# Twelve sublayers on two streams: work divided into phases per stream, turns unrolled, three-bank evictions in L2Ffn

### Which function is being tuned?

```python
x = x + _L0_attn_ref(_layernorm(x), ...)                  # gated recurrence
x = x + _L0_xattn_ref(_layernorm(x), ctx_1024, ...)       # cross attention, 8 heads of 64, context normed
x = x + _L0_ffn_ref(_layernorm(x), ...)                   # 8 experts with a capacity
x = x + _L1_attn_ref(_layernorm(x), ...)                  # below
x = x + _L1_xattn_ref(_layernorm(x), ctx_1024, ctx_1024, ...)   # mLSTM cell
x = x + _L1_ffn_ref(_layernorm(x), ...)                   # one ternary matrix
x = x + _L2_attn_ref(_layernorm(x), ...)                  # latent attention
x = x + _L2_xattn_ref(_layernorm(x), ctx_1024, mask_BxS2_ik0, ...)  # 16 heads of 8, masked
x = x + _L2_ffn_ref(_layernorm(x), ...)                   # 8 experts, below
x = x + _L3_attn_ref(_layernorm(x), ...)                  # 16 heads of 8, rotary
x = x + _L3_xattn_ref(_layernorm(x), ctx_1024, ctx_1024, mask_BxS2_ik1, ...)
x = x + _L3_ffn_ref(_layernorm(x), ...)                   # 8 experts, one matrix each

# L1_attn: a recurrence with a data-dependent decay
x1 = tanh(tanh(x_lerp @ xl_w1.T) @ xl_w2.T + xl_b2)
w = tanh(w_in @ w_w1.T) @ w_w2.T + w_b
wd = exp(-exp(w))
def step(S, xs):
    r_t, k_t, v_t, w_t = xs
    o_t = einsum('bhk,bhkv->bhv', r_t, S) + sum(r_t * bonus * k_t, -1) * v_t
    S = S * w_t[..., None] + k_t[..., None] * v_t[..., None, :]
    return S, o_t
o = (groupnorm(o) * gn_weight + gn_bias) * silu(g)

# L2_ffn: every expert on every token, the two best weighted
for e in range(8):
    h = silu(xe @ w1[e].T) * (xe @ w3[e].T)       # 352 wide
    y = y + where(m, h @ w2[e].T, 0.0)
```

### What does the change do?

Each program becomes one of a single stream and a single turn, written as a generator that yields at the end of a phase; every sublayer has a fixed number of phases. A phase holds several steps. `alternate` puts together, for each engine, phase i of stream 0, then phase i of stream 1 (`LAG` is 0). The four turns are written out, semaphores are counted on and never cleared, and loads of a next turn are issued by SyncE's program as buffers come free. L2Ffn computes the three parts of an expert's hidden layer in three banks, and one Silu and one product read all three at once; the gate and up weights are padded from 352 to 384 columns. L0Ffn computes its experts for each stream by itself. Since other phases may stand between, the programs return to ScalarE's table of logarithm and exponential after each Tanh, Sigmoid and Silu phase of each stream. The diff, cut to its core:

```diff
+LAG = 0
+
+def alternate(stream_programs, phases):
+    for i in range(phases + LAG):
+        if i < phases:
+            next(stream_programs[0])
+        if i >= LAG:
+            next(stream_programs[1])
...
-        with nc.Fori(0, turns) as turn:
-            with nc.Block() as block:
...
-                @block.vector
-                def _(eng):
-                    for u in each_sublayer(eng):
-                        u.dve_program(eng)
...
-            for q in k.sems + [next_in] + ctok_in + mask_in + moe_in:
-                nc.sync.sem_clear(q)
-            nc.all_engine_barrier()
-        nc.sync.wait_ge(x_free, 32)
+        both = lambda eng, program: alternate([stream(eng, s, program) for s in S], phases)
+        with nc.Block() as block:
...
+            @block.vector
+            def _(eng):
+                both(eng, lambda u: u.dve_program(eng))
...
 class L0Attn(Sub):
...
+        eng.wait_ge(u.pe.sem, u.pe.at("a"))
+        eng.activation(k.b("t4", s), k.psum[s][1][:], ACT.Sigmoid).then_inc(u.act.sem, u.act.one("sig"))
         log_and_exp_table(eng)
+        yield
...
 class L1Attn(Sub):
...
+        eng.wait_ge(u.pe.sem, u.pe.at("w1"))
+        eng.activation(k.b("t4", s, slice(0, 32)), k.psum[s][2][0:32, :], ACT.Tanh).then_inc(u.act.sem, u.act.one("w1"))
+        log_and_exp_table(eng)
+        yield
+        eng.wait_ge(u.pe.sem, u.pe.at("x0"))
+        eng.activation(k.b("t5", s), k.psum[s][0][:], ACT.Tanh, bias=k.weight("l1a_b2")).then_inc(u.act.sem, u.act.one("x1"))
+        eng.wait_ge(u.pe.sem, u.pe.at("x0e"))
+        eng.activation(k.b("t6", s, slice(0, 32)), k.psum[s][1][0:32, :], ACT.Tanh, ...)
+        log_and_exp_table(eng)
+        yield
...
+        eng.activation(k.b("t4", s, slice(0, 64)), k.psum[s][3][0:64, :], ACT.Tanh).then_inc(u.act.sem, u.act.one("ww1"))
+        log_and_exp_table(eng)
+        yield
...
+        eng.activation(k.b("t11", s), k.psum[s][3][:], ACT.Silu).then_inc(u.act.sem, u.act.one("silu"))
+        log_and_exp_table(eng)
+        yield
...
         for j in range(self.PAIRS):
             w = f"t{4 + j % 2}"
-            for s in S:
-                eng.wait_ge(u.pe.sem, u.pe.at(f"vb{j}", s))
-                if j >= 2:
-                    eng.wait_ge(u.pe.sem, u.pe.at(f"os{j - 2}", s))
-                eng.tensor_tensor(k.b(w, s), k.b("t13", s), k.psum[s][j % 2][:], ALU.mult).then_inc(u.dve.sem, u.dve.one(f"kv{j}", s))
-            for s in S:
-                eng.wait_ge(u.dve.sem, u.dve.at(f"kv{j}", s))
-                eng.tensor_tensor_scan(k.b(w, s), k.b("t12", s), k.b(w, s), 0.0, ALU.mult, ALU.add)\
-                   .then_inc(u.dve.sem, u.dve.one(f"scan{j}", s))
-            for s in S:
-                eng.wait_ge(u.dve.sem, u.dve.at(f"scan{j}", s))
-                eng.tensor_tensor(k.b(w, s), k.b(w, s), k.b("t3", s), ALU.mult).then_inc(u.dve.sem, u.dve.one(f"rt{j}", s))
+            eng.wait_ge(u.pe.sem, u.pe.at(f"vb{j}"))
+            if j >= 2:
+                eng.wait_ge(u.pe.sem, u.pe.at(f"os{j - 2}"))
+            eng.tensor_tensor(k.b(w, s), k.b("t13", s), k.psum[s][j % 2][:], ALU.mult).then_inc(u.dve.sem, u.dve.one(f"kv{j}"))
+            eng.wait_ge(u.dve.sem, u.dve.at(f"kv{j}"))
+            eng.tensor_tensor_scan(k.b(w, s), k.b("t12", s), k.b(w, s), 0.0, ALU.mult, ALU.add)\
+               .then_inc(u.dve.sem, u.dve.one(f"scan{j}"))
+            eng.wait_ge(u.dve.sem, u.dve.at(f"scan{j}"))
+            eng.tensor_tensor(k.b(w, s), k.b(w, s), k.b("t3", s), ALU.mult).then_inc(u.dve.sem, u.dve.one(f"rt{j}"))
+            yield
...
 class L2Ffn(Sub):
...
+    def pe_product(self, eng, name, e):
+        k, u, s = self.k, self, self.s
+        if name == "v":
+            eng.wait_ge(u.act.sem, u.act.at(f"silu{e}"))
+        elif e:
+            eng.wait_ge(u.dve.sem, u.dve.at(f"hid{e - 1}"))
+        for c in range(self.TILES):
+            at = (e * self.TILES + c) * 128
+            mm = eng.matmul(k.psum[s][c][:], k.weight("l2f_w1" if name == "u" else "l2f_w3")[:, at:at + 128], k.b("h", s),
+                            start=True, stop=True)
+        mm.then_inc(u.pe.sem, u.pe.one(f"{name}{e}"))
...
+        for e in range(8):
+            self.pe_product(eng, "u", e)
+            yield
+            if e:
+                self.pe_down(eng, e - 1)
+            yield
+            self.pe_product(eng, "v", e)
+            yield
...
+            eng.activation(k.wide(s, 6, 3), self.products(), ACT.Silu).then_inc(u.act.sem, u.act.one(f"silu{e}"))
+            log_and_exp_table(eng)
+            yield
+            yield
+            yield
...
+        eng.tensor_tensor(k.wide(s, 9, 3), k.wide(s, 6, 3), self.products(), ALU.mult)\
+           .then_inc(u.dve.sem, u.dve.one(f"hid{e}"))
```

More of the change, by code:

```diff
@@ L36, with __init__, at, one @@
 class Steps:
[L40 to L51, removed]
+    def __init__(self, sem, names, turn):
+        self.sem, self.done, self.order = sem, 0, names
+        self.number = {step: turn * len(names) + k + 1 for k, step in enumerate(names)}
+        assert len(self.number) == len(names)
+    def at(self, name):
+        return self.number[name]
+    def one(self, name):
+        assert self.order[self.done] == name, (name, self.order[self.done])
         self.done += 1
@@ new lines, with output_ready, __init__, input_ready @@
+class Load:
+    def output_ready(self, eng):
+        pass
+class CtxNorm(Sub):
+    PHASES = 0
+    def __init__(self, core, prev, s, turn):
+        super().__init__(core, prev, s, turn)
+        self.pe = self.steps("ctx_pe", Norm.PE)
+        self.act = self.steps("ctx_act", Norm.ACT)
+        self.dve = self.steps("ctx_dve", Norm.DVE)
+        self.norm = Norm(core, self, src="c", out="cn", banks=(2, 3), work="t9")
+    def input_ready(self, eng):
+        self.prev.output_ready(eng)
+        eng.wait_ge(self.k.c_in[self.s], 16 * (self.turn + 1))
+    def output_ready(self, eng):
+        self.prev.output_ready(eng)
+    def pe_program(self, eng):
+        yield from idle(0)
+    act_program = dve_program = pe_program
@@ L319, in dve_program @@
[L319 to L327, removed]
-               .then_inc(u.dve.sem, u.dve.one("scan", s))
@@ L500, in values, with pe_out @@
+    def pe_out(self, eng, hh):
+        k, u, s = self.k, self, self.s
+        first = 4 * hh
+        eng.wait_ge(u.act.sem, u.act.at(f"outs{first + 3}"))
+        for p in range(4):
+            at = (first + p) * 128
+            mm = eng.matmul(k.psum[s][0][:], k.weight("l0x_wo")[:, at:at + 128], k.b(f"t{5 + p}", s),
+                            start=p == 0, stop=p == 3)
+        mm.then_inc(u.pe.sem, u.pe.one(f"wo{hh}"))
     def values(self, s, j):
@@ L664 @@
+        yield
+    def pool_program(self, eng):
+        k, u, s = self.k, self, self.s
+        u.input_ready(eng)
+        eng.tensor_scalar(k.b("t4", s), k.b("cn", s), k.weight("l0x_ln_c_w"), k.weight("l0x_ln_c_b"),
+                          ALU.mult, ALU.add).then_inc(u.gps.sem, u.gps.one("ctxa"))
+        yield from idle(self.PHASES)
 class Gate:
@@ new lines, in pe @@
+        k, u, s = self.k, self.sub, self.sub.s
+        eng.wait_ge(u.dve.sem, u.dve.at("h"))
+        for t in range(NT):
+            mm = eng.matmul(k.psum[s][3][:, t * 8:t * 8 + 8], k.b("h", s)[:, t * 128:(t + 1) * 128],
+                            k.weight(self.weight), start=True, stop=True)
+        mm.then_inc(u.pe.sem, u.pe.one("logit"))
+    def act(self, eng):
+        u = self.sub
+        eng.wait_ge(u.dve.sem, u.dve.at("gsub"))
+        eng.activation(self.g(0), self.g(0), ACT.Exp).then_inc(u.act.sem, u.act.one("gexp"))
@@ new lines, in pe_down @@
+    def pe_down(self, eng, e):
+        k, u, s = self.k, self, self.s
+        eng.wait_ge(u.act.sem, u.act.at(f"relu{e}"))
+        if e >= 2:
+            eng.wait_ge(u.dve.sem, u.dve.at(f"y{e - 2}"))
+        for c in range(self.HID):
+            mm = eng.matmul(k.psum[s][2 + e % 2][:, 0:80],
+                            k.weight("l0f_w2")[:, (e * 4 + c) * 128:(e * 4 + c + 1) * 128],
+                            self.hidden(e)[:, c * 80:(c + 1) * 80], start=c == 0, stop=c == self.HID - 1)
+        mm.then_inc(u.pe.sem, u.pe.one(f"down{e}"))
@@ new lines, in pe_program @@
+        for t in range(NT):
+            mm = eng.transpose(k.psum[s][0][:, t * 128:(t + 1) * 128], k.b("h", s)[:, t * 128:(t + 1) * 128], k.const("ident"))
+        mm.then_inc(u.pe.sem, u.pe.one("htok"))
+        yield
+        yield
+        yield
+        eng.wait_ge(u.dve.sem, u.dve.at("gboth"))
+        eng.matmul(k.psum[s][3][:, 0:32], k.const("earlier"), self.gate.g(7), start=True, stop=True)\
+           .then_inc(u.pe.sem, u.pe.one("rank"))
+        yield
+        eng.wait_ge(u.dve.sem, u.dve.at("gated"))
@@ new lines, in pe_program @@
+        for t in range(NT):
+            mm = eng.transpose(k.psum[s][1][0:80, t * 128:(t + 1) * 128], k.b("t5", s)[:, t * 80:(t + 1) * 80], k.const("ident"))
+        mm.then_inc(u.pe.sem, u.pe.one("gt"))
```

(208 more changed lines are left out.)

3204 lines of the change are left out of this document (1574 added, 1630 removed).

### What does the profiler show before the change?

How to read it: one execution, slowest core, us unless ns; L and a number is a source line. 1 busy time by engine, 2 the same in 40 slices (tenths; PEclk the granted TensorE clock), 3 DMA queues, 4 the chain that set the end, 5 groups by cost and what they waited for, 6 DMA issues and landing times. The chain is left out here.

```text
span 3116.7 us, 50928 instructions
## 1 busy us (share of the span) xinstructions
PE 2642.2 (85%) x21402; PEld 1576.6 (51%) x21402; DVE 1600.6 (51%) x3671; ACT 1016.4 (33%) x1885; POOL 148.1 (5%) x116
## 2 busy tenths in 40 slices
PE   6988778999798877899878887789987887779998
PEld 2653345556455334565645533456564553346655
DVE  3328646446333854635633385463563339446355
ACT  3331244224333124422333313442234330344232
POOL 0000201010000020101000002010100000210010
PEclk9988877998797977899889797789888979787988
DMA  4010000000201000000020100000002010000000
GB/s 180 2 58 0 1 2 1 1 1 15 83 2 58 1 1 2 1 1 1 15 83 2 58 0 1 2 1 1 1 18 80 1 58 0 1 2 1 1 1 21
DMA packets 17303, 58.97 MB, mean 19 GB/s; under 512 B 9632, under 2 KB 9760, under 8 KB 15648
## 3 DMA queue, kind: packets, MB, share of 16 engines
q1 hardware_dynamic: 16912, 53.27, 4.9%
q10 hardware_dynamic: 144, 2.22, 0.2%
HBM read 53.38 MB, written 2.10 MB: 18 GB/s over the span
## 5 line engine op out<-in xcount | busy, mean ns | idle before, releaser
L2165 PE MATMUL psum<-h,moe_weights 128*128 128x512 f32 (+1 forms) x768 | 346.2, 609 | 0.0
L2211 DVE TENSOR_TENSOR tmp<-tmp,psum 128x512 f32<-128x512 f32 (+1 forms) x192 | 131.5, 685 | 286.2 <-PE psum L2165 283.7
L2165 PEld LDWEIGHTS psum<-h,moe_weights 128*128 128x128 f32 (+1 forms) x768 | 141.0, 187 | 181.9 <-issue 174.4
L2187 ACT ACTIVATE tmp<-psum 128x512 f32<-128x512 f32 (+1 forms) x192 | 114.3, 595 | 363.4 <-PE psum L2165 357.3
L1974 PE MATMUL psum<-tmp,consts 128*128 128x512 f32 x256 | 135.1, 653 | 64.5 <-DVE tmp L2079 64.5
L2146 PEld LDWEIGHTS psum<-moe_weights,tmp 128*128 128x128 f32 (+1 forms) x1536 | 176.2, 191 | 16.8 <-issue 13.4
L2146 PE MATMUL psum<-moe_weights,tmp 128*128 128x128 f32 (+1 forms) x1536 | 177.1, 275 | 0.0
L2075 DVE TENSOR_TENSOR_SCAN tmp<-tmp 128x512 f32<-128x512 f32 x128 | 149.3, 1207 | 0.0
L188 PE MATMUL psum<-x,consts 128*128 128x512 f32 x176 | 120.0, 809 | 32.0 <-DVE x L337 19.6
L213 ACT ACTIVATE tmp<-psum 128x512 f32<-128x512 f32 x104 | 62.1, 597 | 258.2 <-PE psum L188 258.2
L202 DVE TENSOR_TENSOR h<-psum,tmp 128x512 f32<-128x512 f32 x72 | 49.8, 692 | 175.7 <-ACT tmp L222 175.7
(11 more groups left out here) (368 smaller groups left out, 4759.8 us busy)
## 6 DMA issues: line engine op xcount, KB each, us to landing
moe_weights<-moe_d SPq DMA_DIRECT2D x4, 4356.0 KB, 12.8
moe_weights<-moe_d SPq DMA_DIRECT2D x4, 4120.0 KB, 14.8
tmp<-x_t SPq DMA_DIRECT2D x10, 256.0 KB, 2.7
c<-ctx_t SPq DMA_DIRECT2D x10, 256.0 KB, 2.7
weights<-weights_d SPq DMA_DIRECT2D x1, 2243.0 KB, 17.7
weights<-weights_d ACTq DMA_DIRECT2D x1, 2164.0 KB, 11.4
ctok<-ctx_tok SPq DMA_DIRECT2D x8, 256.0 KB, 10.8
fill<-mask SPq DMA_DIRECT2D x32, 64.0 KB, 8.9
```

Source lines behind the costliest of these rows:

```text
L2165: eng.matmul(k.psum[s][bank][0:m, :], k.weight(w)[:, e * 352 + c * 128:e * 352 + c * 128 + m], k.b("h", s), start=True, stop=True).then_in ...
L2187: eng.activation(k.b(f"t{7 + i % 2}", s, rows), k.psum[s][0][rows, :], ACT.Silu)\
L2211: eng.tensor_tensor(self.hidden(s, i, rows), k.b(f"t{7 + i % 2}", s, rows), k.psum[s][1][rows, :], ALU.mult).then_inc(u.dve.sem, u.dve.one ...
```

### How long did it take before?

| | before |
|---|---|
| median of 3 runs | 3131.42 us |
| profiled execution, its own time | 3118.37 us |
| span of the profile | 3116.7 us |
| mean granted TensorE clock | 0.867 |
| TensorE matmul busy | 2642.2 us (85%) |
| VectorE busy | 1600.6 us (51%) |
| ScalarE busy | 1016.4 us (33%) |
| GpSimd busy | 148.1 us (5%) |
| instructions | 50928 |

### What happened to the run time?

New time over old: 1.0757, so slower.

| | before | after |
|---|---|---|
| median | 3135.58 us (4 runs, 3117.15 to 3141.97) | 3370.5 us (4 runs, 3363.1 to 3374.62) |
| ratio to before | | 1.0757, 95% interval 1.0706 to 1.0808 |
| span of the profile | 3116.7 us | 3370.0 us |
| mean granted TensorE clock | 0.867 | 0.818 |

The account below looks back on a forecast made before the run. The prediction took TensorE, busy 658.75 of 767.00 us in the last turn, to bound most stages, and VectorE to bound L1Attn's loop. It summed 3131 - 25 + 35 + 30 - 15 = 3156 us, between 3080 and 3215.

Parts of the forecast that it names:

- its likeliest side: Whole kernel: slower had chance 0.40, within 1% 0.35, faster 0.25.
- The gaps between turns, -25 us: Between turns: three idle gaps of TensorE, 8.50 us each, from clearing semaphores and the barrier, go; about -25 us.
- L1Attn's loop, +35 us: L1Attn's 16-step loop, bound by VectorE: lost overlap and added waiting cost 0.56 us a step, 64 steps, about +35 us.
- The loads of ScalarE's table, +30 us: L1Attn, L0Attn and L2Ffn's first expert: three exposed places, 2.56 us each, over 4 turns, about +30 us.
- The gain from the coarser order, -15 us: Elsewhere: TensorE should serve stream 0 while VectorE works on stream 1; allowed -15 us.
- Nothing from L2Ffn's three-bank evictions: L2Ffn, TensorE busy 136.00 of 138.20 us: matmul columns almost unchanged, so no gain beyond other engines' spare time.
- The prediction's strongest way to a faster kernel: TensorE's idle 108 us a turn: a fifth regained, 86 us instead of 15, gives about 3085 us; faster had chance 0.25.

### Why was the prediction wrong?

The prediction said 3156 us, slower by 25 us; the kernel takes 3370.5, slower by 235. Slower was its likeliest side, but the larger part of the loss was in no term of its sum. The sign came out by luck: without the three losses that it did not foresee (141 us in L0Ffn, 92 in the loops of 16 heads, 37 ahead of L1Attn's loop) the two timelines, which differ by 255 us, would have the changed kernel ahead by 15.

**The main cause is L0Ffn, and it was not in the sum.** The diff lets L0Ffn compute its eight experts for each stream by itself: 256 passes of 80 columns in a turn where there were 128 of 160. A pass is one MATMUL of the trace; a float32 matmul here leaves two. The prediction gave this stage no term and no reason for leaving it out, neither for the doubled passes nor for the clock that they would be granted: that is the step that failed. The stage grew from 198.3 to 339.5 us over the four turns, 141 of the 255 us that the two timelines differ by. With the old kernel's matmuls alone cut into halves of 80 columns, that kernel went from 3133.1 to 3273.46 us, and its L0Ffn to 334.4. With the changed kernel's matmuls widened to 128 columns, the changed kernel fell from 3370.5 to 3277.2, though it then computed 60% more columns there, and L0Ffn fell to 235.9. The loops say why. One pass of 160 columns took about 0.15 us at the full clock (16 passes in 2.34 us), one of 80 columns takes 0.21 us at the lower one (8 passes in 1.71 us):

```profile
2507.98 2.34 PE L829 MATMUL psum<-tmp,moe_weights 128*128 128x160 f32 x16
```

```profile
2691.15 1.92 PE L864 MATMUL psum<-tmp,moe_weights 128*128 128x80 f32 x8
2692.86 1.91 PE L853 MATMUL psum<-tmp,moe_weights 128*128 128x80 f32 x8
```

The granted clock is 0.50, or 1.2 GHz, through the changed loop, while TensorE is busy in every microsecond of it (window, busy, clock):

```profile
2688.00:2694.00 6.00, 6.00 (x30) 0.50 0.00 0
...
2718.00:2724.00 6.00, 6.00 (x30) 0.50 0.00 0
```

In the kernel before it starts at 0.50 too and reaches 1.00 within the loop, and so it does with 128 columns. Of the 141 us, the widened kernel gets 104 back, at the full clock, so about three quarters are the clock; some 38 us stay with twice the number of passes. These two runs show that the width of the passes decides here which clock the loop gets; why it does, they do not show. Halving the columns does not halve a pass even at one clock: 16 passes of 160 columns took 4.40 us at the lower clock before the rise, 0.275 each, against 0.21 for 80 columns, and in the widened kernel a pass of 128 also took 0.21 as long as the clock was 0.50. The Trainium skill, page "TensorE: Matmul & The Clock Gate", section "LDWEIGHTS (loading the stationary operand)", says that a weight load's time goes by the columns of the weights. Every pass here loads weights of 128 columns, however narrow its moving operand, and the traces agree in that 80 and 128 columns took the same 0.21 us; that the load is what sets this time is not shown by itself.

**The gaps between turns, -25 us, were about right.** Between two turns TensorE had stood idle for 8.50 us at the loop's barrier. Without it, L0Attn, which held the gap, fell by 27.6 us over the turns. No run put the barrier back alone.

**L1Attn's loop, +35 us, was right, but only half of the stage.** The prediction expected that VectorE would lose the overlap of the two streams' instructions there. One step of one stream takes 2.58 us, so 32 of them 82.6 us, where 16 steps of both streams took 16 x 4.63 = 74.1: +8.5 us a turn, 34 in all. The stage lost 70.9. Nearly all of the rest lies ahead of the loop: the loop's first product on VectorE came 45 us after the start of the stage in the last turn and comes after 54.5 now. TensorE is at the clock of 0.50 there for some 33 us, with matmuls of 512 columns and no idle time, where the kernel before was at it for about 20 us (windows of 10 us, the changed kernel, then the one before):

```profile
2755.00:2765.00 10.00, 10.00 (x16) 0.50 0.16 70
...
2775.00:2785.00 10.00, 10.00 (x11) 0.50 0.00 0
```

```profile
2540.00:2550.00 10.00, 10.00 (x20) 0.67 0.19 80
2550.00:2560.00 10.00, 10.00 (x16) 0.50 0.01 2
2560.00:2570.00 10.00, 10.00 (x19) 0.83 0.00 0
```

That this wait ahead of the loop comes from the clock is read from the trace; no run has undone it. It isn't carried over from L0Ffn's low clock just before: with L0Ffn's matmuls widened L1Attn still took 603.2 us over the four turns (603.9 without), and in the old kernel with them cut in two it took 534.7 (533.0).

**The loads of ScalarE's table, +30 us, were false.** The changed kernel returns to the table of logarithm and exponential after each phase that uses another one, and the prediction counted two of four such places in L1Attn and one more elsewhere as exposed. With nearly all returns of the table taken out, ScalarE did 208.4 us less and the kernel took 3369.1 us, as with them. The Trainium skill, page "ScalarE: Activation LUTs", section "What ACT_TABLE_LOAD costs", gives about 1283 ns for a load, and the trace agrees, with a mean of 1283 ns. The price of a load was right; that it lay on the path was not, as far as the spread of the runs, about 10 us, can tell.

**The gain from the coarser order, -15 us, was too small, and it held in some stages only.** L0Xattn, L1Xattn with L1Ffn, and L2Attn became shorter by 15, 8 and 26 us; no run shows that it was the order that did it. But beyond L1Attn's loop the prediction did not ask where the coarser order costs. In the two sublayers whose loops go over 16 heads, L2Xattn and L3Attn, 92 us were lost. With the streams alternating there operation by operation again, on TensorE, ScalarE and VectorE, the kernel took 3340.96 us; the two stages got back 30 of the 92 us. The rest goes with the clock: in the kernel before it rises in the middle of these loops (in L2Xattn's of the last turn for some 13 us), and in the changed kernel, with either order, it stays at 0.50. What holds it there is open. Adding a matmul of 256 columns to each step did not raise it (3455.8 us). The loop alone does not settle it either: in the kernel before with only L0Ffn's matmuls cut in two, L2Xattn, whose code was untouched, took 60.5, 66.1, 67.2 and 60.5 us in the four turns. The second part of that stage in the first and second turn (window, busy, clock):

```profile
541.00:576.00 35.00, 33.26 (x400) 0.71 0.01 1
1348.00:1389.00 41.00, 40.50 (x382) 0.52 0.01 1
```

The coarser order also shows in L3Ffn, which grew by 18 us over the four turns. There VectorE picks each token's experts in a chain of small instructions, of which it did one for both streams every 0.22 us and now does one for a single stream. TensorE waits 19.5 us over the four turns for the end of this chain, where it waited 3.1. This is the lost overlap that the prediction priced in L1Attn's loop, at a place where it did not look; it is read from the traces alone.

**Nothing from L2Ffn's three-bank evictions was nearly right.** TensorE still bounds the stage, busy 136.22 of 141.80 us at a clock of 0.97. The stage takes 9 us more over the four turns. In the kernel before TensorE never waited ahead of the products of the hidden layer; now it does so for 3.2 us a turn, for the one product (L2377) and the one Silu (L2363) that read three banks at once:

```profile
L2316 PE MATMUL psum<-h,moe_weights 128*128 128x512 f32 x192 | 87.6, 612 | 3.2 <-DVE tmp L2377 2.5 <-ACT tmp L2363 0.7
```

No run has put the old evictions back.

The prediction's strongest way to a faster kernel, more overlap, may be what the stages that shortened show. Together with the gaps that is about 77 us. The other stages lost 332 us; for 104 us of that, in L0Ffn, the widened matmuls show that it is time at the lower clock, and for the further part in the loops of 16 heads and ahead of L1Attn's loop the traces show the lower clock beside the loss.

### What carries over to other kernels?

When a change splits a matmul's moving operand, price the stage by passes, and read the granted clock of the old loop before taking its time per pass over: the new loop may be granted the other level, and here two halves of 80 columns took almost three times as long as one of 160. A row that shows TensorE busy throughout does not show that it runs at its full rate; read the clock beside it. Before loads of a table on an engine that waits for others are priced, ask whether they lie on the path: here 162 of them did not show in the time.

### What the hardware did that was not expected

- Through about 54 us of matmuls back to back, TensorE busy 6.00 of 6.00 us in each stretch, the granted clock stayed at 0.50; with 128 instead of 80 columns it rose to 1.00 within the loop, and the pass fell from 0.21 to 0.11 us.
- In the loops of 16 heads the same operations ran at 0.50 nearly throughout or rose to 1.00 midway, from one turn or kernel to another: a step took 5.65 us at the lower clock, and its first group of 16 passes (L1402, L1296 before) 1.98 or 1.09 us.
- A matmul of 256 columns added to each of these steps left the clock at 0.50 and cost its own 0.83 us.
